# Fused cross-attention and FFN: first maxima bursts from the query block, keys turned between the folds, FFN steps with high halves first and Gelu read from PSUM

### What does this kernel compute?

```python
# B, S, DM = 8, 256, 256; L, DC = 1601, 64; H, DK = 16, 128
kv_rope = kv_c * cos[None] + _rotate_half(kv_c) * sin[None]
q_r = jnp.einsum('bshq,hqr->bhsr', q_big, W_qr)
k_r = jnp.einsum('bld,hdr->bhlr', kv_rope, W_kr)
attn = jax.nn.softmax(jnp.einsum('bhsr,bhlr->bhsl', q_r, k_r), axis=-1)
ctx_c = jnp.einsum('bhsl,bld->bhsd', attn, kv_rope)
ctx_lat = jnp.einsum('bhsd,hkd->bshk', ctx_c, w_kc_kv)
x = x + ctx_lat.reshape(b, s, H * K) @ Wo.T
...
thought = layer_norm(norm(x), in_gamma, in_beta)[:, -1, :] @ agg_w + agg_b
for _ in range(4):
    t = layer_norm(thought, pn_gamma, pn_beta)
    t = jax.nn.gelu(t @ d1_w + d1_b, approximate=False)
    thought = thought + (t @ d2_w + d2_b)
out = u + sigmoid(u @ gate_w + gate_b) * (thought @ bc_w + bc_b)[:, None, :]
```

### Which lines change?

The maxima bursts take their query operand from `q_hi`, with one head on each half of the partitions, and no longer from the copy in `qq` that DMAs fill; the pairing of matmuls to banks and of results to columns of `mx` is changed to suit. In the prologue, the first batch's keys are turned between the four `mw` folds, one half copied by VectorE and the other by ScalarE, and copied to `k_up` ahead of the queries' DMAs; the bursts of the first pair stand between the output folds; ScalarE copies each output fold twice, and GpSimd and no longer VectorE makes its low half. In the FFN the bias is added by one matmul, Gelu reads PSUM, and the products of the high halves come first in `d1` and `d2`.

```diff
@@ sync
+            sp.wait_ge(kt_copied, 2)
+            for i in range(2):
+                move_up(0, i)
             move_queries(0, 0)
+            for i in range(2):
+                move_x(0, i)
             move_queries(1, 1)
-            for i in range(2):
-                move_keys(0, 0, i)
...
-            sp.dma_start(d1bs[:, :], d1_b).then_inc(in_ffn, 16)
+            sp.dma_start(d1bs[:, :], d1_b.rearrange("p t -> t p"), allow_slow_non_contiguous=True).then_inc(in_ffn, 16)
@@ gpsimd
+            for i in range(4):
+                hi, lo = (w[:, 2 * i:2 * i + 2, :].rearrange("p a b -> p (a b)") for w in nw)
+                pool.wait_ge(fold_copied, 12 + 2 * (i + 1))
+                pool.tensor_tensor(lo, nw_wide[:, i * 512:(i + 1) * 512], hi, ALU.subtract).then_inc(nw_low, 1)
@@ scalar
+                copy(flat(nw[0][:, 2 * i:2 * i + 2, :]), bank, scale=SW).then_inc(fold_copied, 1)
+                copy(nw_wide[:, i * 512:(i + 1) * 512], bank, scale=SW).then_inc(fold_copied, 1)
...
+            for k, i in enumerate(MW_ORDER):
+                if k == 2:
+                    copy_keys(0, 0, 1, first_key_bank(1))
+                act.wait_ge(fold, 8 + k + 1)
+                copy(mw[0][:, i // 2, (i % 2) * 512:(i % 2 + 1) * 512], fold_bank(k), scale=SW).then_inc(fold_copied, 1)
...
-            for i in range(2):
-                copy_nw(i)
-            for i in range(2):
-                copy_keys(0, 0, i, first_key_bank(i))
-            for i in range(2, 4):
+            for i in range(4):
                 copy_nw(i)
             copy_row(0, 0)
+            act.wait_ge(nw_low, 4)
...
-                    act.wait_ge(pre8, k - 1)
-                    for dst in (ht, hs[0]):
-                        act.activation(dst[:, :, :], hp[:, :, :], ACT.Gelu).then_inc(gelu8, 1)
+                    act.wait_ge(lin8, 2 * (k - 2) + 2)
+                    for dst in (hs[0], ht):
+                        act.activation(dst[:, :, :], ps_s[:, 0, 0:HB * B].rearrange("p (t b) -> p t b", b=B), ACT.Gelu,
+                                       scale=1.0 / SW).then_inc(gelu8, 1)
@@ tensor
             for k, i in enumerate(MW_ORDER):
                 pe.wait_ge(fold_copied, (6, 6, 8, 8)[k])
+                if k % 2 == 0:
+                    keys_turned(0, 0, k // 2, first_key_bank(k // 2))
...
                 for i in range(4):
-                    a, c = (4 * b + i) // 3, (4 * b + i) % 3
-                    r = slice(0, 64) if i % 2 == 0 else slice(64, 128)
-                    keys = (k_hl, k_up)[i % 2][par][r, c * 512:(c + 1) * 512]
-                    mm = pe.matmul(ps_m[:, i, :], qq[p % 4][r, 0, a * 128:(a + 1) * 128], keys, start=True, stop=True)
+                    st, c = (2 * b + i // 2) // 3, (2 * b + i // 2) % 3
+                    h = i % 2
+                    r = slice(64 * h, 64 * h + 64)
+                    mm = pe.matmul(ps_m[:, i, :], q_hi[p % 2][r, st * 128:(st + 1) * 128], (k_hl, k_up)[h][par][r, c * 512:(c + 1) * 512],
+                                   start=True, stop=True)
...
             pe.wait_ge(fold_low, 4)
+            pe.wait_ge(kt_copied, 2)
+            pe.wait_ge(in_ku, 32)
+            maxima(0, 0, 0, 0)
             pe.wait_ge(in_wc, 32)
             for p in range(4):
                 fold_out(p)
-            pe.wait_ge(dve_const, 2)
-            for i in range(2):
-                keys_turned(0, 0, i, first_key_bank(i))
+            maxima(0, 0, 0, 1)
             pe.wait_ge(ql_done, 2)
             for p in range(4, NP):
                 fold_out(p)
-            pe.wait_ge(kt_copied, 2)
-            pe.wait_ge(in_ku, 32)
+            maxima(0, 0, 0, 2)
             pe.wait_ge(in_qq[0], QQ_DMAS)
-            for j in range(KT):
-                maxima_slot(0, 0, 0, j)
-            pe.wait_ge(fold_low, 8)
+            maxima_tail(0, 0, 0)
+            pe.wait_ge(fold_copied, 20)
             max_row(0)
-            pe.wait_ge(in_qq[1], QQ_DMAS)
-            for j in range(EARLY):
-                maxima_slot(0, 1, 1, j)
+            maxima(0, 1, 1, 0)
+            pe.wait_ge(nw_low, 4)
...
+                            if t + EARLY == MX_TAIL:
+                                pe.wait_ge(in_qq[(p + 1) % 2], QQ_DMAS * ((g + 1) // 2 + 1))
...
-                                pe.wait_ge(in_qq[p % 2], n * (QQ_DMAS * 4) + QQ_DMAS * ((p + 2) // 2 + 1))
+                                pe.wait_ge(qh_done, g + 3)
...
             for k in range(K_STEPS):
+                if k:
+                    pe.wait_ge(gelu8, 2 * k)
+                else:
+                    pe.wait_ge(bias8, 1)
+                pe.matmul(ps_s[:, 0, 0:HB * B].rearrange("p (t b) -> p t b", t=HB), d1bs[:, :], sels[:, :, 0:B],
+                          start=True, stop=False, skip_group_check=True)
                 turn(k + 1, w8)
-                for hb in range(HB):
-                    for mt in range(2):
-                        for i, (w, x_) in enumerate(SPLIT):
+                for w, x_ in ((0, 0), (1, 0), (0, 1)):
+                    if w == 0:
+                        pe.wait_ge((trh8, trc8)[x_], k + 1 + x_)
+                    for hb in range(HB):
+                        for mt in range(2):
...
-                pe.wait_ge(low8, k + 1)
-                for mt in range(2):
-                    for hb in range(HB):
-                        for i, (w, x_) in enumerate(SPLIT):
+                for w, x_ in ((0, 0), (1, 0), (0, 1)):
+                    if x_ == 0:
+                        pe.wait_ge(gelu8, 2 * k + 1)
+                    else:
+                        pe.wait_ge(low8, k + 1)
+                    for mt in range(2):
+                        for hb in range(HB):
@@ vector
+            dve.wait_ge(kt_done, 1)
+            dve.tensor_copy(k_hl[0][:, key_half(0)], first_key_bank(0)[:, 0:1024]).then_inc(kt_copied, 1)
...
-            for i in range(4):
-                nh, nl = (w[:, 2 * i:2 * i + 2, :].rearrange("p a b -> p (a b)") for w in nw)
-                fold_low_part(nh, nl, (ps_s[:, 0, :], ps_s[:, 1, :], ps_o[:, 0, :], ps_x[:, :])[i], 12 + i + 1)
             for k in range(MX_OPS):
                 read_maxima(0, 0, k)
...
-                link(dve.tensor_copy(hi, ps_x[:, 0:2 * B]))
+                dve.tensor_copy(hi, ps_x[:, 0:2 * B]).then_inc(trh8, 1)
+                dve.wait_ge(trh8, k)
                 dve.tensor_tensor(lo, ps_x[:, 0:2 * B], hi, ALU.subtract).then_inc(trc8, 1)
...
-                dve.wait_ge(lin8, 2 * k + 2)
-                dve.scalar_tensor_tensor(hp[:, :, :], ps_s[:, 0, 0:HB * B].rearrange("p (t b) -> p t b", b=B), 1.0 / SW,
-                                         d1bs[:, :].unsqueeze(2).to_broadcast([128, HB, B]), ALU.mult, ALU.add).then_inc(pre8, 1)
```

More of the change, by code:

```diff
@@ L135, in build_xattn_ffn @@
         bwt = mw[0][:, :, :].rearrange("p a b -> p (a b)").bitcast(F32).rearrange("p (g k) -> p g k", g=NP)
+        nw_wide = big[:, 0:NP * DM]
         m1t = nw32[:, :].rearrange("p (g m) -> p g m", g=NP)
@@ L145, in build_xattn_ffn @@
         bb8 = sb("bb8", [B, DM])
-        d1bs = sb("d1bs", [128, HB])
+        d1bs = sb("d1bs", [HB, 128])
         sels = sb("sels", [B, B, 128])
@@ L152, in build_xattn_ffn @@
         yc = sb("yc", [128, 2, B])
-        hp = sb("hp", [128, HB, B])
         ht = sb("ht", [128, HB, B])
@@ L169, in build_xattn_ffn @@
         pads, dve_const = sem("pads"), sem("dve_const")
-        fold, fold_copied, fold_low = sem("fold"), sem("fold_copied"), sem("fold_low")
+        fold, fold_copied, fold_low, nw_low = (sem(s) for s in ("fold", "fold_copied", "fold_low", "nw_low"))
         ln, ln_dev, xn_act, xn_dve, xt_done, xt_copied, xt_low = (
@@ L184, in build_xattn_ffn @@
         t_dve = sem("t_dve")
-        var8, dev8, tr_in, tr8, trc8, lin8, pre8, gelu8, low8, col8, colc8 = (
-            sem(s) for s in ("var8", "dev8", "tr_in", "tr8", "trc8", "lin8", "pre8", "gelu8", "low8", "col8", "colc8"))
+        var8, dev8, tr_in, tr8, trc8, trh8, bias8, lin8, gelu8, low8, col8, colc8 = (
+            sem(s) for s in ("var8", "dev8", "tr_in", "tr8", "trc8", "trh8", "bias8", "lin8", "gelu8", "low8", "col8", "colc8"))
         u_ready, xb_ready, spread, mixed, var_f, dev_f, coef_f, normed, scaled, stored = (
@@ L280, in turn_ctx, with move_up, move_x @@
                                        ctx_hl[:, :, :].rearrange("p w c -> p (w c)")).then_inc(in_ct, 16)
+            def move_up(par, i):
+                sp.dma_start(k_up[par][64:128, key_half(i)], k_hl[par][0:64, key_half(i)]).then_inc(in_ku, 16)
+            def move_x(par, i):
+                sp.dma_start(k_hx[par][0:64, key_half(i)], k_hl[par][0:64, key_half(i)]).then_inc(in_kx, 16)
             def move_keys(n, par, i):
                 sp.wait_ge(kt_copied, n * 2 + (i + 1))
-                sp.dma_start(k_up[par][64:128, key_half(i)], k_hl[par][0:64, key_half(i)]).then_inc(in_ku, 16)
-                sp.dma_start(k_hx[par][0:64, key_half(i)], k_hl[par][0:64, key_half(i)]).then_inc(in_kx, 16)
```

(48 more changed lines are left out.)

### What did one profiled run look like?

The page is one execution under the profiler, slowest core; times in us unless marked ns, Lnnn a source line. Parts: engine busy times, 40 slices in busy tenths (PEclk is TensorE's granted clock), DMA queues, the critical chain, the costliest instruction groups (busy, mean ns, idle before and its releaser), DMA issues.

```text
span 1058.2 us, 33892 instructions
## 1 busy us (share of the span) xinstructions
PE 978.0 (92%) x14398; PEld 622.0 (59%) x14398; DVE 899.4 (85%) x1168; ACT 665.1 (63%) x1259; POOL 806.2 (76%) x534
## 2 busy tenths in 40 slices
PE   5679999999999999999999999999999999998461
PEld 3435666666666666666666666666666666666340
DVE  7579899798979889898979897998989897888558
ACT  2546776576657766576657665776657665766323
POOL 0349988797888978897879788897889786877713
PEclk9979999999999999999999999999999999999555
DMA  9321111011111111011101111111111130100002
GB/s 338 125 59 27 38 33 42 22 37 28 43 24 27 32 33 42 20 37 33 42 22 37 27 42 26 27 32 33 43 19 37 33 107 22 27 20 12 1 1 80
DMA packets 78100, 45.81 MB, mean 43 GB/s; under 512 B 42423, under 2 KB 74486, under 8 KB 77502
## 3 DMA queue, kind: packets, MB, share of 16 engines
q1 hardware_dynamic: 67262, 37.10, 13.5%
q10 hardware_dynamic: 10688, 6.56, 2.2%
HBM read 17.27 MB, written 2.10 MB: 18 GB/s over the span
## 4 chain that ended last, share of the span: by engine, by line
PE 82%; DVE 8%; DMA 3%; ACT 2%; issue 2%; ACTq 1%; SPq 1%; DVEq 0%
PE ps_s L845 16%; PE ps_s L846 15%; PE ps_o L760 9%; PE ps_m L702 9%; PE ps_o L763 9%; PE ps_o L770 9%; PE ps_x L690 4%; PE ps_x L787 3%; DVE mx L1041 1%; DMA plo_all<-wkr_t_dram 1%; PE ps_x L723 1%; PE ps_x L816 1%; ACT big L537 1%; ACTq L496 1%; DVE xnt L1148 1%
## 5 line engine op out<-in xcount | busy, mean ns | idle before, releaser
L229 POOL TENSOR_TENSOR plo_all<-big 128x1024 f16<-128x1024 f32 x320 | 614.7, 1935 | 171.1 <-ACT big L537 169.0
L537 ACT ACTIVATE big<-ps_s 128x512 f32<-128x512 f32 x768 | 450.5, 596 | 258.7 <-PE ps_s L846 223.1
L1041 DVE TENSOR_REDUCE mx<-ps_m 128x2 f32<-128x1024 f32 x384 | 451.8, 1215 | 61.7 <-PE ps_m L702 58.7
L845 PE MATMUL ps_s<-qq,k_hl 128*128 128x512 f16 (+1 forms) x832 | 317.0, 381 | 4.6 <-ACT big L537 4.2
L846 PE MATMUL ps_s<-qq,k_hx 128*128 128x512 f16 (+1 forms) x832 | 316.1, 380 | 0.0
L760 PEld LDWEIGHTS ps_o<-k,big 128*128 128x128 bf16 x3072 | 180.9, 98 | 131.1 <-issue 23.3
L770 PE MATMUL ps_o<-k,plo_all 128*128 128x65 f16 x3072 | 218.3, 193 | 1.6 <-DVE plo_all L229 0.8
L760 PE MATMUL ps_o<-k,big 128*128 128x65 f16 x3072 | 219.0, 193 | 0.2 <-DVE ctx_m L1070 0.2
L763 PE MATMUL ps_o<-k,big 128*128 128x64 f16 x3072 | 219.1, 193 | 0.0
L229 DVE TENSOR_TENSOR plo_all<-big 128x512 f16<-128x512 f32 x128 | 160.4, 1253 | 0.8 <-ACT big L537 0.8
L770 PEld LDWEIGHTS ps_o<-k,plo_all 128*128 128x128 f16 x3072 | 144.6, 97 | 1.8 <-DVE plo_all L229 0.9
(11 more groups left out here) (186 smaller groups left out, 915.6 us busy)
## 6 DMA issues: line engine op xcount, KB each, us to landing
qq<-q_hi SPq DMA_DIRECT2D x128, 32.0 KB, 1.9
qq<-q_hi ACTq DMA_DIRECT2D x128, 32.0 KB, 1.9
qq<-q_lo SPq DMA_DIRECT2D x128, 32.0 KB, 1.9
tables<-kv_dram SPq DMA_DIRECT2D x8, 384.0 KB
xs<-x_dram SPq DMA_DIRECT2D x4, 512.0 KB, 12.9
big<-wq_dram SPq DMA_DIRECT2D x1, 2048.0 KB, 14.6
big<-wo_t_dram SPq DMA_DIRECT2D x1, 2048.0 KB, 18.3
tables<-d_w_dram SPq DMA_DIRECT2D x2, 1024.0 KB, 6.5
```

The source lines that it names most:

```text
L229: eng.tensor_tensor(lo[0:r, c], p[0:r, c], hi[0:r, :], ALU.subtract).then_inc(done, 1)
L537: act.activation(probs(t)[0:r, :], ps_s[0:r, (p * KT + t) % 2, :], ACT.Exp, scale=1.0 / SC).then_inc(p_done, 1)
L845: pe.matmul(ps_s[0:r, j % 2, :], k_hl[par][:, c], qq[p % 4][:, 0, :], start=True, stop=False)
L1041: dve.tensor_reduce(mx[:, u_:v_ + 1:v_ - u_], ps_m[:, i:i + 2, :], AX.X, ALU.max).then_inc(mx_read, 1)
```

### How long did it take before?

| what | us |
|---|---|
| time, median of 3 | 1059.85 (1059.14 to 1061.44) |
| the profiled execution, own time | 1060.04 |
| its span in the profile | 1058.2 |
| PE busy (x14398 matmuls) | 978.0 (92%) |
| DVE busy | 899.4 (85%) |
| ACT busy | 665.1 (63%) |
| POOL busy | 806.2 (76%) |
| chain that ended last: PE, DVE, DMA, ACT | 82%, 8%, 3%, 2% |

### Faster or slower?

New time over old: 0.9894, so faster.

The changed kernel took 1048.95 us (median of 4, 1047.18 to 1049.49), against 1060.09 us for the kernel before beside it (median of 4). The ratio is 0.9894, 95% interval 0.9881 to 0.9907: about 11 us faster. The prediction was 1049.5 us. The kernel before had a median of 1058.77 us and of 1059.55 us when it was timed again beside the later runs, so the gain of 11.1 us is known to about 1 us.

What follows compares the result with a forecast made beforehand. Chains of waits were taken to bound the kernel at both ends, and TensorE the loop between. The sum was 1059.85 - 7.0 (prologue) - 3.4 (FFN) = 1049.5 us, between 1046.5 and 1053.5.

Steps and rivals of the forecast that it cites:

- the prologue: Start of the kernel: moving the keys ahead of the queries starts VectorE's reductions 7.2 us earlier; 7.0 us taken off.
- The first reduction, forecast at 44.0 us: Prologue: queries end near 42.8 us, VectorE writes one low half, then starts reductions near 44.0, 7.2 us earlier.
- From the first reduction to the first scores: Prologue: three pairs of reductions (2.36 us a pair) and a tail, claimed unchanged in length.
- the slow clock: Start of the loop: the stretch at the slow clock was claimed to stay as long as it was.
- the burst's idle time: 384 bursts, cost unchanged: 9.0 us idle in all, partly in the prologue; earlier operands give back under 1 us.
- The FFN, forecast -3.4 us: FFN: 0.26 us bias-to-Gelu, about 0.4 Gelu-to-d2 and about 0.2 at d1 saved; 0.85 us a step, 3.4 in four.
- The way to the other side: Loop: new operand or moved wait delays 64 units by 0.2 us each, costing 12.8 us; chance of slower 0.03.

### Why was the prediction right?

The forecast was 1049.5 us (-7.0 in the prologue, -3.4 in the FFN, nothing in the loop); measured 1048.95 us. The main cause of the measured 11 us is that the first batch's keys are turned and copied ahead of the queries, so that the first burst of matmuls for the maxima no longer waits for the keys' DMA: VectorE's first reduction of a burst starts at 43.85 and not at 51.26 us, and the first scores at 53.81 and not at 61.76 us. With the keys turned and copied at their old place, and all else changed, the kernel was about 6 us slower than the whole change (compared by the ratios to the kernel before), and what was left, 3.2 us, is about the FFN's part alone.

**The first reduction, forecast at 44.0 us: right.** It started at 43.85. With the keys turned at their old place it started 5.0 us later (48.98 for 43.95 us); with the first burst made to wait for the query's DMAs, as before the change, it started 2.05 us later, and the kernel took about 2.8 us more. The two make 7.1 us. The gap that they have to explain is 7.05 us in the pair of kernels that these runs are built on (the transposing DMAs replaced by plain copies) and 7.4 us in the real pair.

**From the first reduction to the first scores "unchanged in length", and the slow clock "staying as long as it was": the term that was mis-sized.** This stretch took 9.96 us and not 10.50, and the first unit (one batch and one pair of heads) 11.66 and not 13.34 us. The granted clock, 0.50 to 0.54 before between 48 and 66 us, was 1.00 after: TensorE no longer idles for the 4 us ahead of the first burst, and folds stand between the bursts. A part of this was lost again, which the forecast did not have either: ScalarE loads the table for Exp behind the first scores and no longer beside them, so the first Exp comes 7.20 us earlier and not 7.95. In all the prologue gave 8.9 us by the end of the first unit (7.20 at the first Exp, 1.68 in the unit) and not 7.0. That is one execution of each kernel. In the pair without the transposes it gave 7.6 us, and in the five traces of the changed prologue, each against the kernel before in its own form, it gave 7.0 to 8.9; so the term is short by up to 1.9 us, and in one execution it is met. The kernel before with idle matmuls in its gaps shows the same clock effect by itself: read cycles of 2.87 and not 3.09 us, 0.56 us less from the first burst to the first scores, and 1.0 us less in the first unit. The Trainium skill, TensorE: Matmul & The Clock Gate, Part 1, says that the throttled clock is the default and that recent activity releases it, and that the point of change varies between runs. This case agrees: 0.54 before and 1.00 after in the same stretch, and 0.83 in four other executions of the changed prologue.

**The loop, where the burst's idle time was to give back under 1 us: right in what it said, but it left out what the loop took.** The idle time in front of the bursts fell from 9.0 to 2.0 us, nearly all of it in the prologue. The loop took 1.08 us longer. ScalarE's issues of two DMAs a unit take 0.47 or 0.6 us each as a rule, but 0.9 to 1.9 us in 6 to 9 of the 122 cases in the loop of every trace; of these 77 long ones in ten traces 71 started up to 0.8 us behind the start of a 16 KB fetch of TensorE's instructions, and six up to 0.45 us ahead of it. The next Exp is then late and TensorE waits. The places follow the count of TensorE's instructions: five kernels with the same count had them in the same six units, though they reached the loop up to 7.6 us apart, and with 52 or 176 instructions added to a wait they all moved to other units. With idle matmuls in the prologue of the kernel before, the loop lost 2.5 us with not a line of it changed.

So the total was met partly by luck: in the real pair the prologue gave 1.9 us more than forecast, the FFN 0.2 us more, and the loop took 1.1 us that the forecast did not have. In the pair without the transposes the gain was 9.3 us. The forecast of 10.4 lies between the two.

**The FFN, forecast -3.4 us: right.** From the last Exp to the end it took 3.6 us less, and with the FFN's part put back the kernel took 3.4 us more. In one step: d1 starts 0.23 and not 0.44 us behind the high half, from d1's start to Gelu 1.48 and not 1.81 us, from Gelu to d2 0.28 and not 0.72 us. That is 0.98 us a step, 3.9 in four; the first step gets less, since the turn of u (1.09 us on TensorE) stands ahead of its d2, which starts 0.71 us behind Gelu.

**The way to the other side, a delay of 0.2 us in each of 64 units by the new operand or the moved wait (1062.3 us): it did not come.** Neither held TensorE in the loop: from 70 to 960 us its waits are for Exp (5.6 us) and once for VectorE (0.2 us), and no wait of a burst is among them. The loop's loss was 1.1 us and has another cause.

That the long issues come from the fetch itself rests on their times and on the moved places; what in the chip makes the issue wait is open, and no kernel without long issues was found.

### What carries over to other kernels?

Where a serial prologue ends in a wait for a DMA, look for what is ready earlier than the program order uses it: moving the producer by a few places started VectorE's reductions 5.0 us earlier here with hardly a step made shorter, and the engine that is woken earlier may keep its clock. When a wait is added ahead of ScalarE's first use of a function, look in the trace where its table load went: here it slipped behind the first scores, for 0.75 us. Size a chain by its waits and by its clock, since a stretch that is tighter packed can run at the upper level. Differences of one or two microseconds in a long loop can come from where TensorE's instruction fetches fall against another engine's DMA issues, so before blaming the change compare the loop's units one by one with a kernel whose loop is untouched. And read a difference of this size from more than one execution: the same two prologues were 7.6 us apart in one pair of traces and 8.9 us in another.

### What did the runs show of the hardware?

- An instruction fetch (16 KB, about every 256 TensorE instructions, 8 us apart in this loop) goes with a longer DMA issue of ScalarE: one that starts up to 0.8 us behind it, or is running when it begins, can take 0.9 to 1.9 us and not 0.47 or 0.6, in 6 to 9 of 122 cases, 2.1 us for a pair. No issue away from a fetch took over 0.9 us.
- The units where this happens follow the count of TensorE's instructions ahead of them, not the time. Adding 78 instructions to the prologue went with 2.5 us more in a loop of 894 us; adding 52 or 176 moved the long issues and left the total where it was.
- The same prologue was granted 1.00 between 48 and 58 us in one execution and 0.83 in four others; the first weight load ended between 12.2 and 13.5 us over the traces. Together they moved the first Exp of the same prologue by up to 1.4 us (55.78 to 57.15 us).
- A table load of ScalarE took 1.28 us and can stand beside or behind the matmuls that its first Exp waits for: 1.22 or 1.97 us from the first scores to the first Exp.
